# A macaron block with 4-bit weights: down scales by gather, last products by token halves, the residual added in PSUM, query rows by DMA

## The chip, the cores and the metric

The kernel runs on the 8 cores of one Trainium2 chip, with the same program on each. A core takes one half of the tokens of one of the 4 sequences as its own, and reads the whole sequence of 256 tokens. No core talks to another. The time is that of the slowest core, in microseconds (us). Lower is better.

## The reference

A block of three parts: a quantized feed-forward layer with half weight, attention, and the same feed-forward layer again. What is computed, cut to what matters:

```python
def _dequant(qw, qz, sc, g_idx):
    # W[i,j] = sc[g[i],j] * (wq[i,j] - (zq[g[i],j] + 1)); wq, zq are 4-bit numbers, 8 in a word
    return sc[g_idx] * (wq - zq[g_idx])

def ffn(x, ...):                                   # HIDDEN 512, INTER 1376, groups of 128 rows
    w_gu = _dequant(qweight_gu, qzeros_gu, scales_gu, g_idx_gu)        # 512 x 2752, 4 groups
    gate, up = split(x @ w_gu)
    w_d = _dequant(qweight_down, qzeros_down, scales_down, g_idx_down) # 1376 x 512, 10 groups
    return (silu(gate) * up) @ w_d

def attn(x):                                       # 32 heads of 16, one shared key and value head
    q, k, v = split(x @ Wqkv)
    s = where(causal, q @ k.T / 4 + slope[head] * (pos_k - pos_q), -1e30)
    return softmax(s) @ v @ Wo

x = x + 0.5 * ffn(layernorm(x))
x = x + attn(layernorm(x))
x = x + 0.5 * ffn(layernorm(x))
```

The index lists `g_idx` are inputs, so the group of a weight row is looked up and not assumed.

## The kernel before

Every engine has its own instruction list, written out by hand in one block per engine; semaphores are the only order between them. There is no scheduler. The stages are these.

**Start.** x, constants, scales and zeros are loaded; SyncE (SP) issues most transfers. VectorE makes one-hot rows of the groups, TensorE transposes them into selectors, ScalarE copies these. TensorE also runs dummy products (`stay_warm`, L1131) so as not to stand idle. VectorE computes the layer norm (`rstd_of_root`, L711; `xn_tile`, L751), TensorE transposes it (`transposes`, L1049).

**First feed-forward, for all 256 tokens.** It runs over 11 slices j of 128 inner rows (the last has 96). Each weight is a sum of two float32r parts, `hi` and `lo`, and so is each activation; a product is three matmuls (hi hi, lo hi, hi lo). For slice j:
- the gate and up weights: TensorE spreads the scales into a bank (`spread_scales`, L1067, units u = 2j and 2j+1), VectorE multiplies the nibbles in place (`gu_scale`, L774), ScalarE rounds to hi (`gu_high`, L556), VectorE subtracts (`gu_low`, L781). These run one slice ahead of the products.
- TensorE: `gate_up(j, g)` (L1099, 12 matmuls each for gate and up), `less_zeros` (L1112), later `down(j)` (L1122, 6 matmuls of 128x512), two slices behind.
- the inner values: ScalarE `silu`, VectorE `h_mul` (L802), ScalarE `h_high` (L577), VectorE `h_low` (L807).
- the down weights: SP loads the words, each row eight times over, into `raw_d` (3 buffers); VectorE shifts and masks (`d_unpack`, L786); GpSimd subtracts the zeros (`down_sub`, L450), which it had gathered by row index from DRAM (`gather_zeros`, L462, 3 buffers `zd`); TensorE spreads the scales (`spread_down_scales`, L1077) into a bank; VectorE multiplies (`d_scale`, L794); ScalarE rounds (`d_high`, L565); GpSimd subtracts (`down_low`, L454). `down(j)` waits for `d_lo` of slice j.

GpSimd's list in slice order is `down_sub(j+1)`, `down_low(j)`, `gather_zeros(j+4)`; `down_sub(j+1)` waits for `h_low(j)`.

**Attention.** x is updated from the two accumulation banks (L913), normed (L923), transposed (L1203), projected (L1211). One-hot products lay out the query rows of 8 pairs m (`select(m)`, L1226 and L1228), ScalarE and VectorE copy them to `qp` (L621, L936). Then come scores, maxima, shifted scores, exponentials, values, and the output projection (`project`, L1312).

**Second feed-forward, for the core's own 128 tokens.** VectorE adds x to the projection (L989), takes the moments (L694), subtracts the mean (L998); TensorE transposes (L1369) and multiplies with the weights kept in SBUF (L1392, L1418).

The waits around the change, in the code before:

```python
            def down_sub(j):
                pool.wait_ge(dw_ok, j + 1)
                if j >= 1:
                    pool.wait_ge(h_lo, j)
                pool.wait_ge(zd_in[j % NR], 16 * (j // NR + 1))
```

## Time and profile before

| | us |
|---|---|
| median of 3 runs | 150.66 (150.41 to 151.96) |
| the profiled execution, its own time | 151.4 |
| its span on the slowest core (core 3) | 149.6 |
| spans of the 8 cores | 148.2 to 149.6 |
| TensorE busy in the span | 137.3 |
| VectorE | 97.7 |
| ScalarE | 61.8 |
| GpSimd | 51.4 |

A span runs from the first to the last instruction of a core. Busy times come from one profiled execution; TensorE's are of pipelined instructions, whose modelled lengths overlap, so the distance between two starts tells more than a length. The granted TensorE clock was 1.00 of full speed on core 3.

### The profile page before, as it was taken

To read this page: it belongs to the slowest core of one execution; us is meant where nothing else is said; L and a number is where in the kernel's file an instruction comes from. 1 tells how busy PE (TensorE), PEld (TensorE's weight loads), DVE (VectorE), ACT (ScalarE), POOL (GpSimd) and SP (SyncE) were. 2 spreads that over 40 slices of the span, in tenths; PEclk is the share of its full clock that TensorE was granted. 3 is DMA by queue.
4 is the path that set the end of the run, shared out by engine and by line. 5 is a ranking of instruction groups with operands and counts; after the bars stand their busy time and mean duration, and the time that the engine had idled before them with its cause. 6 is when DMAs were issued, how large, how long until landed. Compare 5 with 4: busy or idle time off the path is not lost.

```text
span 149.6 us, 2768 instructions; the slowest of 8 cores (148.2 to 149.6 us)
## 1 busy us (share of the span) xinstructions
PE 137.3 (92%) x1072; PEld 110.9 (74%) x1072; DVE 97.7 (65%) x198; ACT 61.8 (41%) x129; POOL 51.4 (34%) x60
## 2 busy tenths in 40 slices
PE   6989958769999999999999799999799899999992
PEld 2446947759999989999974778875456378889992
DVE  6899679999979999976548226896436560221312
ACT  4255354254455165524450725469956010221110
POOL 8131603997678668725872900000000000000000
PEclk9999999999999999999999999999999999999999
DMA  7649990257446335411729000000000000000002
GB/s 126 150 107 238 230 267 15 36 122 165 123 119 112 86 84 91 112 65 24 276 56 220 11 20 0 4 0 0 4 0 4 0 0 4 0 0 0 0 0 70
DMA packets 6471, 11.01 MB, mean 74 GB/s; under 512 B 1003, under 2 KB 2691, under 8 KB 6455
## 3 DMA queue, kind: packets, MB, share of 16 engines
q1 hardware_dynamic: 5315, 7.88, 20.4%
q0 software_dynamic: 864, 2.82, 9.9%
q8 instruction: 8, 0.13, 0.4%
q10 hardware_dynamic: 280, 0.14, 0.3%
q14 instruction: 4, 0.03, 0.1%
HBM read 10.33 MB, written 0.35 MB: 71 GB/s over the span
## 4 chain that ended last, share of the span: by engine, by line
PE 74%; DVE 11%; ACT 6%; DMA 4%; issue 3%; SPq 1%; DVEq 0%; ACTq 0%
PE bank L1099 15%; PE bank L1392 10%; PE bank L1122 9%; PE bank L1418 5%; DMA x<-x 4%; PE bank L1131 4%; PE bank L1067 3%; PE bank L1303 3%; ACT qp L631 3%; PE bank L1211 3%; PE bank L1312 2%; PE bank L1259 2%; PE bank L1286 2%; DVE w_gu L781 1%; PE bank L1077 1%
## 5 line engine op out<-in xcount | busy, mean ns | idle before, releaser
L1099 PE MATMUL bank<-xt,w_gu 128*128 128x256 f32 (+1 forms) x240 | 31.7, 283 | 0.8 <-ACT sil L571 0.8
L1099 PEld LDWEIGHTS bank<-xt,w_gu 128*128 128x128 f32 (+1 forms) x240 | 30.7, 188 | 1.4 <-ACT w_gu L556 0.9
L450 POOL TENSOR_TENSOR raw_d<-raw_d,zd 128x512 int32<-128x512 int32 (+1 forms) x11 | 14.7, 1337 | 17.7 <-issue 10.2
L1122 PE MATMUL bank<-w_d,hs 128*128 128x512 f32 (+1 forms) x66 | 16.7, 393 | 0.0
L1392 PE MATMUL bank<-w_gu,xt 128*128 128x512 f32 (+1 forms) x72 | 16.4, 377 | 0.2 <-ACT xt L665 0.2
L1131 PE MATMUL bank<-idle_b 128*128 128x512 bf16 x55 | 14.9, 423 | 1.3 <-POOL idle_b L429 1.3
L454 POOL TENSOR_TENSOR w_d<-wf,w_d 128x512 fp32r<-128x512 f32 (+1 forms) x11 | 14.3, 1299 | 1.8 <-ACT w_d L565 1.8
L1392 PEld LDWEIGHTS bank<-w_gu,xt 128*128 128x128 f32 x72 | 13.0, 188 | 2.4 <-ACT xt L665 0.5
L781 DVE TENSOR_TENSOR w_gu<-bank,w_gu 128x512 fp32r<-128x512 f32 (+1 forms) x22 | 13.9, 673 | 0.6
L774 DVE TENSOR_TENSOR bank<-raw,bank 128x512 f32<-128x512 uint8 (+1 forms) x22 | 14.0, 676 | 0.3 <-PE bank L1067 0.2
L565 ACT CAST w_d<-wf 128x512 fp32r<-128x512 f32 (+1 forms) x11 | 6.8, 621 | 17.4 <-DVE wf L794 17.4
L1122 PEld LDWEIGHTS bank<-w_d,hs 128*128 128x128 f32 (+1 forms) x66 | 11.8, 188 | 2.1
L462 POOL DMA_INDIRECT zd<-down_zero_rows,gdi x11 | 11.0, 1003 | 5.8 <-issue 5.1
L556 ACT CAST w_gu<-bank 128x512 fp32r<-128x512 f32 (+1 forms) x20 | 11.4, 576 | 2.0 <-DVE bank L774 1.8
L1131 PEld LDWEIGHTS bank<-idle_b 128*128 128x128 bf16 x55 | 5.6, 107 | 8.6 <-issue 2.9
L1067 PE MATMUL bank<-sz_sp,sel_gu 72*128 72x256 f32 (+2 forms) x44 | 9.0, 289 | 1.2 <-DVE w_gu L781 1.2
L1030 DVE SCALAR_TENSOR_TENSOR h<-bank,rstd,sil 128x512 f32<-128x512 f32 (+1 forms) x3 | 2.1, 695 | 11.1 <-PE bank L1400 8.1
L577 ACT CAST hs<-hf 128x256 fp32r<-128x256 f32 (+1 forms) x11 | 4.5, 406 | 11.8 <-PE bank L1122 9.4
L1067 PEld LDWEIGHTS bank<-sz_sp,sel_gu 72*128 72x128 f32 (+1 forms) x44 | 7.0, 188 | 3.0 <-DVE w_gu L781 2.2
L786 DVE TENSOR_SCALAR raw_d<-raw_d,cp 128x512 int32<-128x512 int32 (+1 forms) x11 | 8.6, 780 | 0.0
L1418 PE MATMUL bank<-w_d,ht 128*128 128x256 f32 (+1 forms) x66 | 8.3, 282 | 0.0
L946 DVE TENSOR_REDUCE nm<-bank 128x2 f32<-128x512 f32 (+1 forms) x12 | 7.5, 684 | 1.1 <-PE bank L1259 1.1
(161 smaller groups left out, 233.4 us busy)
## 6 DMA issues: line engine op xcount, KB each, us to landing
raw_d<-qw_d SPq DMA_DIRECT2D x10, 256.0 KB
w_at<-w_qkv SPq DMA_DIRECT2D x1, 1088.0 KB, 6.8
w_out<-w_o SPq DMA_DIRECT2D x4, 256.0 KB, 5.1
x<-x SPq DMA_DIRECT2D x2, 256.0 KB, 4.2
raw<-qw_gu SPq DMA_DIRECT2D x2, 256.0 KB
raw<-qw_gu SPq DMA_DIRECT2D x2, 240.0 KB
raw<-qw_gu SPq DMA_DIRECT2D x2, 128.0 KB, 4.9
mask_f<-masks SPq DMA_DIRECT2D x1, 256.0 KB, 8.5
```

The source lines that it names most:

```text
L450: nc.gpsimd.tensor_tensor(q, q, zd[0:jw(j), j % NR, :], ALU.subtract).then_inc(d_q, 1)
L454: nc.gpsimd.tensor_tensor(w_d[0:jw(j), j, 1, :], wf[0:jw(j), j % 2, :], w_d[0:jw(j), j, 0, :].bitcast(F32), ALU.subtract).then_inc(d_lo, 1)
L462: nc.gpsimd.indirect_dma_start(zd[0:jw(j), j % NR, :], None, z_rows_dram, row).then_inc(zd_in[j % NR], 16)
L556: nc.scalar.copy(weights(0, u), product(u)).then_inc(gu_hi, 1)
L774: nc.vector.tensor_tensor(w, q, w, ALU.mult).then_inc(gu_w, 1)
L781: nc.vector.tensor_tensor(weights(1, u), product(u), weights(0, u).bitcast(F32), ALU.subtract).then_inc(gu_lo, 1)
L1067: ins = nc.tensor.matmul(product(u)[:, k, :, :], sel[:, 2 * h + k, :], rows[:, :, cols(j)], start=True, stop=True)
L1099: nc.tensor.matmul(out, w_gu[:, j, a, k, g, 0:jw(j)], xt[:, b, k, :], start=(i == 0 and k == 0), stop=False)
L1122: ins = nc.tensor.matmul(acc[n][:, :], hs[0:jw(j), j % 2, a, n * P:(n + 1) * P], w_d[0:jw(j), j, b, :], start=(j == 0 and q == 0), stop=(j ...
L1131: nc.tensor.matmul(idle_bank[:, :], idle_b[:, 0:P], idle_b[:, :], start=True, stop=True)
L1392: nc.tensor.matmul(out[:, 0:n * P].rearrange("p (j n) -> p j n", n=P), xt[:, b, k, 0:P], w_gu[:, first:first + n, a, k, g, :], start=((a, ...
L1418: ins = nc.tensor.matmul(acc2[n][:, 0:D // 2], ht[0:jw(j), j, a, :], w_d[0:jw(j), j, b, half], start=(j == 0 and q == 0), stop=(j == NJ - ...
```

## The change

The change has four parts, and new places for steps on every engine.

1. **Down scales.** The scales are copied beside the zeros in DRAM, and one gather of 4 KB rows brings zeros and scales of a slice to `zs` (3 buffers). The selectors and products for the down scales (`down_selectors`, `spread_down_scales`, `sd_p`, `sel_d`) are gone, and `d_scale` reads its scale from SBUF. The freed bank makes `scale_ps` four banks, so `spread_scales` runs a unit further ahead. The group sums move to a bank of `acc`, and before two products of slice 0.
2. **Order of the down steps.** `down_sub(j)` for j up to LATE = 4 waits for `h_low(j)` and `d_scale(j-1)`; later ones wait for `d_scale(j-1)`. `hs` has a third buffer. The loading order changes, and the masks are rounded by ScalarE in place of VectorE.
3. **The last down products.** `down(j, halves)`: the last three slices are done for the first 128 tokens, then for the other 128. The update, moments and norm of the first half are issued before those of the second. The dummy products there are 9, 3 and 1 in place of 20.
4. **Attention.** `select` runs for 4 pairs in place of 8; the query rows of two groups are moved by 12 small DMAs, 6 of SP and 6 of GpSimd. The core's own x goes into the projection's bank as two float32r products with an identity (`own_tokens`), so the moments and the mean's subtraction read that bank, and ScalarE copies it to `x2` for the end.

```diff
@@ sync
-            sp_.dma_start(bulk[:, :], t["bulk"]).then_inc(bulk_in, 16)
...
-            load_raw(1)
-            sp_.wait_ge(sz_zero, 1)
+            sp_.wait_ge(sz_zero, 2)
...
+            sp_.wait_ge(zd_ok, 1)
+            zeros = bass.AP(zs_dram.tensor, 0, [[2 * D, G_D], [D // 8, 8], [1, D // 8]])
+            sp_.dma_start(zeros, zdi[:, :]).then_inc(zd_out, 16)
+            load_raw(1)
...
             load_raw_d(0)
+            load_raw(2)
             load_raw_d(1)
             load_raw_d(2)
...
             for j in range(NR, NJ):
                 load_raw_d(j)
+                if j == NR:
+                    sp_.dma_start(mask_f[:, :], t["masks"]).then_inc(mask_in, 16)
+                    load_raw(3)
...
+            sp_.wait_ge(q_hi, 2)
+            for h in range(2):
+                sp_.dma_start(*moved_rows(0, h, 0, 0)).then_inc(q_rows[0], 16)
+                sp_.dma_start(*moved_rows(0, h, 0, 2)).then_inc(q_rows[0], 16)
+            sp_.wait_ge(q_lo, 2)
+            for h in range(2):
+                sp_.dma_start(*moved_rows(0, h, 1, 1)).then_inc(q_rows[0], 16)
@@ gpsimd
+            pool.dma_start(bulk[:, :], t["bulk"]).then_inc(bulk_in, 16)
             nc.gpsimd.memset(idle_b[:, :], 0.0).then_inc(idle_ok, 1)
...
                 pool.wait_ge(dw_ok, j + 1)
-                if j >= 1:
-                    pool.wait_ge(h_lo, j)
-                pool.wait_ge(zd_in[j % NR], 16 * (j // NR + 1))
+                if j <= LATE:
+                    pool.wait_ge(h_lo, j + 1)
+                if 1 <= j <= LATE:
+                    pool.wait_ge(d_w, j)
+                if j >= LATE + 2:
+                    pool.wait_ge(d_w, j)
+                pool.wait_ge(zs_in[j % NR], 16 * (j // NR + 1))
...
-            def gather_zeros(j):
+            def gather(j):
                 if j >= NR:
-                    pool.wait_ge(d_q, j - NR + 1)
+                    pool.wait_ge(d_w, j - NR + 1)
...
+            pool.wait_ge(q_hi, 2)
+            for h in range(2):
+                pool.dma_start(*moved_rows(1, h, 0, 0)).then_inc(q_rows[1], 16)
+                pool.dma_start(*moved_rows(1, h, 0, 2)).then_inc(q_rows[1], 16)
...
+            nc.gpsimd.tensor_copy(own[:, 0, :], x[:, 0, :]).then_inc(own_hi, 1)
+            pool.wait_ge(own_hi, 1)
+            nc.gpsimd.tensor_tensor(own[:, 1, :], x[:, 0, :], own[:, 0, :].bitcast(F32), ALU.subtract).then_inc(own_lo, 1)
@@ vector
-                dve.wait_ge(d_s, j + 1)
                 dve.wait_ge(d_q, j + 1)
...
-                                               in1=scale_d_ps[0:jw(j), :], op0=ALU.subtract, op1=ALU.mult).then_inc(d_w, 1)
+                                               in1=zs[0:jw(j), j % NR, D:2 * D].bitcast(F32), op0=ALU.subtract, op1=ALU.mult).then_inc(d_w, 1)
...
+            update(0)
+            for _ in rstd_of_root(2, (0,)):
+                pass
+            update(1)
+            newton = rstd_of_root(3, (1,))
+            next(newton)
+            xa_norm(0)
+            for _ in newton:
+                pass
+            xa_norm(1)
...
-            st.did(nc.vector.tensor_tensor(x2[:, :], x[:, 0, :], y_bank[:, :], ALU.add))
-            st.wait()
-            moments(0, x2[:, :])
+            moments(0, y_bank[:, :])
@@ tensor
+            for n in range(2):
+                for j in (NJ - 3, NJ - 2, NJ - 1):
+                    down(j, (n,))
...
-            stay_warm(20)
             for n in range(2):
+                stay_warm((9, 3)[n])
                 pe.wait_ge(xn_ok, n + 3)
...
+            def own_tokens():
+                pe.wait_ge(own_lo, 1)
+                pe.wait_ge(max_ok, N1)
+                for a in range(2):
+                    nc.tensor.matmul(y_bank[:, :], ident_r[:, :], own[:, a, :], start=(a == 0), stop=False)
```

On GpSimd, around slices 3 to 6, stood this before (`raw_d<-raw_d,zd` is `down_sub`, `w_d<-wf,w_d` is `down_low`, the DMA is the gather):

```order
L450 TENSOR_TENSOR raw_d<-raw_d,zd 128x512
L454 TENSOR_TENSOR w_d<-wf,w_d 128x512
L462 DMA zd<-down_zero_rows,gdi 128x512
L450 TENSOR_TENSOR raw_d<-raw_d,zd 128x512
L454 TENSOR_TENSOR w_d<-wf,w_d 128x512
L462 DMA zd<-down_zero_rows,gdi 128x512
```

In the changed kernel the rows from `down_sub(4)` to `down_sub(7)` are these:

```order
L473 TENSOR_TENSOR raw_d<-raw_d,zs 128x512
L485 DMA zs<-down_zero_and_scale_rows,gdi 128x1024
L477 TENSOR_TENSOR w_d<-wf,w_d 128x512
L473 TENSOR_TENSOR raw_d<-raw_d,zs 128x512
L485 DMA zs<-down_zero_and_scale_rows,gdi 128x1024
L473 TENSOR_TENSOR raw_d<-raw_d,zs 128x512
L485 DMA zs<-down_zero_and_scale_rows,gdi 128x1024
L477 TENSOR_TENSOR w_d<-wf,w_d 128x512 x2
L473 TENSOR_TENSOR raw_d<-raw_d,zs 128x512
```

The gather now stands between a slice's subtraction and the `down_low` of the slice before it, and `down_low(4)` stands behind `down_sub(5)`, `gather(7)`, `down_sub(6)` and `gather(8)`.

On VectorE a slice of the loop's first half reads like this in the changed kernel (slice 2; L816 `gu_scale`, L823 `gu_low`, L843 `h_mul`, L828 `d_unpack(2)`, L835 `d_scale(1)`, L848 `h_low(2)`):

```order
L816 TENSOR_TENSOR bank<-raw,bank 128x512 x2
L823 TENSOR_TENSOR w_gu<-bank,w_gu 128x512 x2
L843 TENSOR_TENSOR hf<-sil,bank 128x256
L828 TENSOR_SCALAR raw_d<-raw_d,cp 128x512
L835 SCALAR_TENSOR_TENSOR wf<-raw_d,zs 128x512
L848 TENSOR_TENSOR hs_third<-hf,hs_third 128x256
```

Before, `d_scale` opened a slice and `d_unpack` stood one slice earlier; now both stand between `h_mul` and `h_low`.

On TensorE the end of the first feed-forward was this before (slice 10's products, all the down products that are left, dummies):

```order
L1099 MATMUL bank<-xt,w_gu 96x256 x12
L1112 MATMUL bank<-x_55,sz_sp 96x256
L1122 MATMUL bank<-w_d,hs 128x512 x18
L1131 MATMUL bank<-idle_b 128x512 x20
L1203 MATMUL bank<-cp,xn 128x128 x8
```

In the changed kernel it is this:

```order
L1138 MATMUL bank<-x_55,sz_sp 96x256
L1148 MATMUL bank<-w_d,hs_third 128x512 x3
L1148 MATMUL bank<-w_d,hs 128x512 x6
L1148 MATMUL bank<-w_d,hs_third 128x512 x3
L1148 MATMUL bank<-w_d,hs 128x512 x6
L1159 MATMUL bank<-idle_b 128x512 x9
L1209 MATMUL bank<-cp,xn 128x128 x4
L1159 MATMUL bank<-idle_b 128x512 x3
L1209 MATMUL bank<-cp,xn 128x128 x4
```

The first 9 of the 18 down products are now those of the first 128 tokens, slices 8, 9 and 10.

## Rows read from the trace of the kernel before

**Rows 1.** The chain of waits: start us, us, what; slice 4, and later stage ends.

```profile
39.16 0.24 PE bank L1067 x2
39.40 0.23 PE bank L1077
39.63 1.43 PE bank L1099 x12
41.06 0.12 PE bank L1112
...
42.97 1.39 PE bank L1122 x6
...
73.93 4.11 PE bank L1122 x18
...
84.03 3.84 PE bank L1211 x32
```

**Rows 2.** Timeline of the start: start us, us, engine, line, operation, [idle before].

```profile
8.29 2.32 PE L1131 MATMUL bank<-idle_b 128*128 128x512 bf16 x10
...
9.24 1.27 POOL L474 TENSOR_TENSOR sd_p<-sd_raw,sd_p 10x512 fp32r<-10x512 f32 x1 [2.69 <-ACT sd_p L536]
...
9.36 1.17 DVE L711 SCALAR_TENSOR_TENSOR rstd<-nwt,rstd 128x2 f32<-128x2 f32 x1
...
11.36 0.42 PEld L1049 LDWEIGHTS bank<-cp,xn 128*128 128x128 f32 x4 [1.24 <-DVE xn L751]
```

**Rows 3.** Timeline of VectorE, slice 0: the correction of the group sums.

```profile
16.75 1.10 PE L1084 MATMUL bank<-xt,onehot 128*36 128x256 f32 x8
...
19.25 0.42 DVE L879 SCALAR_TENSOR_TENSOR x<-bank,x 4x256 fp32r<-4x256 f32 x1 [1.83 <-ACT x L587]
```

**Rows 4.** Timeline of GpSimd and VectorE, slice 1: both use the port they share.

```profile
25.70 0.55 DVE L786 TENSOR_SCALAR raw_d<-raw_d,cp 128x512 int32<-128x512 int32 x1
...
26.23 0.96 POOL L462 DMA_INDIRECT zd<-down_zero_rows,gdi  x1 [0.27 <-POOL raw_d L450]
...
27.09 2.95 DVE L786 TENSOR_SCALAR raw_d<-raw_d,cp 128x512 int32<-128x512 int32 x1
...
27.21 1.29 POOL L450 TENSOR_TENSOR raw_d<-raw_d,zd 128x512 int32<-128x512 int32 x1
...
28.46 1.29 POOL L454 TENSOR_TENSOR w_d<-wf,w_d 128x512 fp32r<-128x512 f32 x1
```

**Rows 5.** Timeline of VectorE, slice 4.

```profile
40.04 0.68 DVE L794 SCALAR_TENSOR_TENSOR wf<-raw_d,bank 128x512 f32<-128x512 int32 x1
...
40.64 1.29 DVE L774 TENSOR_TENSOR bank<-raw,bank 128x512 f32<-128x512 uint8 x2
...
43.19 0.41 DVE L802 TENSOR_TENSOR hf<-sil,bank 128x256 f32<-128x256 f32 x1
...
43.52 0.65 DVE L786 TENSOR_SCALAR raw_d<-raw_d,cp 128x512 int32<-128x512 int32 x1
```

**Rows 6.** Timeline, slice 5: unpacking gate and up words beside GpSimd.

```profile
45.23 0.77 DVE L764 TENSOR_SCALAR raw<-raw,cp 128x960 int32<-128x960 int32 x1
45.45 1.71 POOL L450 TENSOR_TENSOR raw_d<-raw_d,zd 128x512 int32<-128x512 int32 x1 [1.52 <-issue]
```

**Rows 7.** The tile zd: time from a gather's issue to its landing.

```profile
DMA to landing us min/median/max: 4.0/5.5/7.3
```

**Rows 8.** Timeline: attention's start, a group of maxima, and the end.

```profile
87.90 0.38 ACT L614 ACTIVATE q_hi_lo<-bank 128x256 fp32r<-128x256 f32 x1 [1.34 <-PE bank L1211]
...
97.39 1.89 DVE L946 TENSOR_REDUCE nm<-bank 128x2 f32<-128x512 f32 x3 [0.26 <-PE bank L1259]
...
117.16 2.10 PE L1131 MATMUL bank<-idle_b 128*128 128x512 bf16 x9
...
117.36 0.69 DVE L989 TENSOR_TENSOR x<-x,bank 128x512 f32<-128x512 f32 x1 [1.46 <-PE bank L1312]
...
119.76 0.66 PE L1369 MATMUL bank<-cp,xn 128*128 128x128 f32 x4 [0.50 <-DVE xn L998]
```

More of the change, by code:

```diff
@@ L191, in macaron_block @@
     q_hi_lo = place("q_hi_lo", [P, 2, 4 * P], F32R, 4)
+    at[0] -= 2 * 4 * P * 4
+    own = place("own", [P, 2, D], F32R, 4)
     mts = place("mts", [2 * PART, 2, P], F32, 4)
@@ L279, in macaron_block @@
         sel_done = sem("queries_selected")
+        q_rows = [sem(f"query_rows_moved{n}") for n in range(2)]
         qp_ok = sem("query_rows_ready")
@@ L1157, in _ @@
             transposes(1)
[L1158 to L1159 removed]
+            for u in range(2, 4):
+                spread_scales(u)
+            stay_warm(3)
             pe.wait_ge(xt_hi, 2)
[L1161 removed]
             for half in range(2):
```

384 lines of the change are left out of this document (176 added, 208 removed).

## The prediction

> **What bounds the kernel now.** I read the chain of waits first. From slice 3 on it is TensorE alone. In slice 4 it holds two spreads of scales (0.24 us), the spread of down scales (0.23), 12 gate matmuls (1.43) with the zero correction (0.12), the same for up, two spreads (0.23) and a down product (1.39) [rows 1]: 2 x 0.24 + 0.23 + 2 x (1.43 + 0.12) + 1.39 = 5.2 us a slice. The up product of slice 4 ends at 42.97 - 0.23 = 42.74, that of slice 10 at 73.93, and the down products end at 73.93 + 4.11 = 78.04 [rows 1]. The start has other bounds: VectorE, and the port that it shares with GpSimd. The timelines show what that costs. A two-element operation took 1.17 us because it stood beside a GpSimd subtraction of 1.27 that began just before it [rows 2]. An unpack of down words took 2.95, until two GpSimd subtractions in a row were over (28.46 + 1.29 = 29.75, and the unpack ended at 30.04) [rows 4]. One that met a single subtraction ended at 26.25, just as the gather behind it began [rows 4]. So the unpack ends about 0.28 after GpSimd does.
>
> **The change, part by part.** I write times of the first feed-forward in the clock of the trace of before, as if its transposes began at 11.36 as they did [rows 2], and add what happens ahead of them as a term of its own.
>
> **Term 1, the start.** The stall of 1.0 us (1.17 for what costs about 0.2) is gone with the GpSimd operation, and x is issued first. VectorE would be ready over 1 us sooner. TensorE is not: before, its dummies and selector transposes ended at 8.29 + 2.32 = 10.61 [rows 2]. Now 18 dummies stand in one run; four of them, at 2.32 / 10 = 0.23, take 0.9 where 11 transposes at about 0.12 took 1.3. That gives 10.2. GpSimd now issues the bulk load ahead of the memset that TensorE waits for: nothing to 0.96 (an issue of a gather [rows 4]) less a memset that is a quarter as long. So 10.2 to 11.0; I take 10.7, which is 0.65 before 11.36. **-0.65** (-1.15 to -0.35).
>
> **Term 2, the first feed-forward.** TensorE alone would gain: 11 spreads of 0.23 to 0.4 go, the slice falls to 5.0. But `down(j)` waits for `d_lo(j)`, and I follow that.
>
> The group sums stand 1.1 earlier (eight products and a spread less ahead of 16.75), and the correction came 2.5 after their start [rows 3], so it comes at 18.15, with 0.45 to the next. Then `gu_scale` 0.65, ScalarE's rounding 0.65, `gu_low` 0.65, `d_unpack` 0.33, 0.33 for `h_mul`, 0.4 on ScalarE, 0.4 for `h_low` and the hand-overs: `h_low(0)` ends at 22.1. A slice on VectorE costs 43.19 - 40.64 = 2.55 for gate and up weights, 0.33 for `h_mul`, 0.60 to 0.68 for `d_scale` [rows 5], 0.33 for an unpack that meets nobody, 0.4 for `h_low`; the long unpack of gate and up words 0.73 [rows 6]. So `h_low(1)` ends at 22.1 + 2.55 + 0.73 + 0.33 + 0.33 + 0.62 + 0.40 = 27.1.
>
> Now GpSimd: `down_sub(j)` waits for `h_low(j)`, and `down_low(j-1)` stands behind it and a gather: 1.30 + 0.16 + 0.96 + 1.30 [rows 4] and 0.1 of gaps and start, 3.8 us. So `d_lo(0)` comes at 30.9, while TensorE, whose weights of slice 2 were ready at 22.1 + 2.55 = 24.65, has finished that slice at about 27.8 and stands 3 us. Up of slice 3 ends at 30.9 + 1.39 + 3.12 = 35.4. From here there is a loop of two engines: the unpack of slice j+1 is ready 2.9 after `h_low(j)`, when `down_low` holds the port, and goes on at 3.8 + 0.28; `d_scale` 0.62 and `h_low` 0.4 follow: **5.1 us a slice**, where TensorE alone would take 5.0. So `h_low` of slices 2, 3, 4 ends at 32.2, 37.3 and (with the second long unpack, 0.72, and the 0.42 by which that once lengthened GpSimd's subtraction [rows 6], 1.71 for 1.29) 43.2, and `d_lo` of 1, 2, 3 comes at 36.0, 41.5, 47.0. Up of slices 4, 5, 6 ends each time 1.39 + 3.12 after that: 40.5, 46.1, 51.5.
>
> Then the order changes. `d_scale(4)` and `d_scale(5)` follow `h_low(5)`, which waits for an unpack blocked by `down_low(3)` and `down_sub(5)` in a row, until 48.3. `d_scale(5)` ends at 50.2; then `down_sub(6)` to 51.8, `gather(8)` to 53.0, `down_low(4)` to 54.3. TensorE wants it at 51.5 + 0.47 = 52.0, and stands 2.3 us. Up of slice 7 ends at 58.8 (before: 42.74 + 3 x 5.2 = 58.4). From slice 7 on `d_lo(j)` has two slices to come, and TensorE sets the pace: 5.0 a slice, without the last spreads 4.5, up of slice 10 at 73.3.
>
> At the end `down_sub(10)` waits for `d_scale(9)` (70.8), and `down_low(9)` behind it holds the port until 73.5, so `d_scale(10)`, whose two inputs are now both in SBUF, waits: 74.1, `d_lo(10)` 76.1, `h_low(10)` 76.5. Three half products (0.69), then nine (2.1): 79.3, for 78.04 before. **+1.3.** Bounds: GpSimd never waited for, 11 slices at 5.0 on VectorE's start: -8; one more delay of each kind (a stall of 0.5 at five slices): +4.
>
> That `d_scale` waits is taken from the two-element operation, which has two SBUF inputs too [rows 2]; every `d_scale` of before had one in PSUM. If it does not wait, the end comes 0.75 sooner. The Trainium skill (SBUF — State Buffer, "Who interferes with whom") says that a VectorE instruction with two SBUF inputs contends with a GpSimd instruction that reads SBUF, and that whoever is first holds the port for its whole instruction. By that rule moving the scales from PSUM to SBUF puts 11 more operations in reach of GpSimd; the trace agrees in the 1.17 us of the two-element operation.
>
> **Term 3, from the last down product to the projection.** Before, 84.03 - 78.04 = 6.0 [rows 1]. Now the first half's update, moments and root are done while the second half's products run: `update(0)` starts at D - 2.1 and its chain (0.69 + 0.69 + 1.0) ends at D + 0.35. Then for the second half 0.69 + 0.69, aggregation and variance 0.35, the first norm 0.5 (it covers the root), two steps 0.35, the second norm 0.5, its transposes 0.5, half a copy 0.4 and a dummy: D + 4.7. **-1.3** (-0.7 to -2).
>
> **Term 4, attention.** Four selects of four matmuls at 0.12 go, but VectorE's maxima (1.89 / 3 = 0.63 each [rows 8]) set most of the pace; I find 0.55 for the sixth maximum and what follows. Against it: the query rows. GpSimd may issue from 88.3 on [rows 8], six times 0.96 + 0.16, so to 95.0, and with the least landing time of a gather, 4.0 [rows 7], they are there at 99.0. The tenth scores want them at 97.7 (98.3 less 0.55). 1.3 late, but only the twelfth scores lead on to the second shifted scores, and those come at 100.6 as before. GpSimd's split of x also stands in VectorE's way once. The identity products (two of 0.23) stand where TensorE waits for ScalarE's rows of maxima. **0** (-0.55 to +1.5).
>
> **Term 5, the second norm.** The addition of 0.69 [rows 8] goes from the path. But nine dummies run until 117.16 + 2.10 = 119.26, and the transposes began at 119.76 [rows 8]: **-0.45** (to -0.7). ScalarE's copy of the bank lies beside TensorE's products, and the transfers that SP is moved past are wanted later than they land. The masks' rounding moves to a ScalarE that is 41% busy: nothing; without that cover 0.8.
>
> Sum: -0.65 + 1.3 - 1.3 + 0 - 0.45 = **-1.1 us**. The profiled execution took 151.4 for a span of 149.6, and stands 0.7 above the median; so it would be 150.3 there, and **149.6** against the median of 150.66.
>
> **The rivals.**
> *The port costs less.* If VectorE's unpack gets in between GpSimd's operations, `h_low(2)` comes 0.7 sooner, the pair of subtractions at slice 5 doesn't add 1.2, and the end isn't held: the same steps give 77.1 for 79.3. For it: one unpack did get in ahead of a gather [rows 4]. Against: it lost to back-to-back operations in the next row. 147.4. If GpSimd is faster than its rows or `d_lo(0)` comes early, more of the 8 us is won: 146.
> *A gather lands late: slower.* `gather(6)` is issued at 44.7 and `down_sub(6)` wants it at 50.5. Half of its bytes took 4.0 to 7.3, 5.5 in the middle [rows 7]. From 5.8 on it delays `down_low(4)`, and TensorE with it. At 5.5 + 4.0 = 9.5 it is 3.7 late, of which about 3.2 stay: 152.8. The words of slice 5, wanted 4.3 after their issue, would do the same. For it: the bytes of a gather double. Against: with half the bytes none took long enough to matter by more than 1.5 us. The Trainium skill (DMA: Bandwidth & Descriptors, "Anatomy of one DMA") gives about 2.0 us and the bytes at 436 GB/s for such a DMA; as an estimate from that page, 0.5 MB would land in 3.2 us, and this rival would not come. The 4.0 us of the fastest row speaks for a slower one.
> *Query rows late.* At 5.5 to landing in place of 4.0 the last scores come 1.5 later: 151.1.
> *The start does nothing, TensorE's gaps remain:* term 1 and 3 at their weak ends give 150.5, within the forecast's own range.
>
> **How the numbers follow.** Forecast case 0.45, its own range 148.3 to 150.9. Port costs less 0.28 (146 to 148.5). Gather or words late 0.17 (151.5 to 154). Query rows late 0.10 (150.5 to 152). A tenth lies below 146.2 or so, and less than a tenth above 152.7: the range is 146.2 to 152.7. A measurement of this kernel can tell about 1% from no change, 149.15 to 152.2 here. Faster by more: 0.28 and a third of the forecast case, 0.43. Slower by more: most of the late gathers and a little of the query rows, 0.15 with 0.03: 0.18. Within 1%: 0.39.
>
> **What would show it.** In the changed profile: TensorE idle of 3 us before `down(0)` and of 2.3 before `down(4)`, put down to GpSimd's `w_d`; `h_low` 5.1 apart in slices 2 to 4; unpacks of over 1 us; `d_scale(10)` stretched; the first transposes at 10.4 to 11.0; 4.7 from the last down product to the projection. It is wrong if the first loop is bound by TensorE from slice 2 on, if a gather or words are waited for, or if TensorE starts late.

## The result, and the profile after

The changed kernel takes 157.75 us in the median (155.98 to 165.87), where the kernel before took 151.31 on the same chip: a ratio of **1.038, 95% interval 1.020 to 1.057**. The forecast was 149.6, with a range to 152.7. Its profiled execution took 157.61 for a span of 155.8 us on the slowest core; before it was 151.4 for 149.6. Ratios leave out the executions in a slower state, as the one of 165.87, in which the cores of one die had a granted clock of 0.81 to 0.87.

The first thing to read is the list of cores, which was even before (148.2 to 149.6 us, clock 0.988 to 1.000). Span and mean granted clock of two cores of after:

```profile
core 4: 155.8 us, clock 0.956
core 5: 151.5 us, clock 0.986
```

The page's rows of the clock and of the DMA engines' share, in 40 slices of 3.9 us, show where: near 34, near 60 and near 85 us the 9s give way.

```profile
PEclk9999999978999985899998799999999999999999
DMA  4434999599243486423805601300000000000001
```

TensorE by stretches on core 4 (start and end, us, busy, granted clock, share of the DMA engines, GB/s):

```profile
32.00:34.00 2.00, 1.76 (x6) 0.78 0.99 203
34.00:37.00 3.00, 3.00 (x16) 0.58 0.98 211
37.00:57.00 20.00, 17.36 (x125) 1.00 0.48 143
57.80:63.00 5.20, 5.20 (x18) 0.50 0.56 202
63.00:81.00 18.00, 17.96 (x126) 0.98 0.41 129
82.70:89.00 6.30, 6.30 (x21) 0.73 0.70 168
```

0.50 is the lower of the two levels, 1.2 GHz in place of 2.4. Each such stretch follows a wait. But not every such wait is followed by one: ahead of `down(4)` all eight cores waited 2.40 to 2.44 us, and from its start to that of `down(5)` it took 5.03 us on cores 0 and 5, 6.4 to 6.5 on four cores and 7.8 on cores 2 and 4. Core 5 and core 4:

```profile
56.96 1.61 PE L1148 MATMUL bank<-w_d,hs 128*128 128x512 f32 x6 [2.41 <-POOL w_d L477]
...
61.99 1.55 PE L1148 MATMUL bank<-w_d,hs_third 128*128 128x512 f32 x6
```

```profile
57.77 2.90 PE L1148 MATMUL bank<-w_d,hs 128*128 128x512 f32 x6 [2.41 <-POOL w_d L477]
...
65.53 1.56 PE L1148 MATMUL bank<-w_d,hs_third 128*128 128x512 f32 x6
```

The timeline where the first one arises (start, us, engine, line, operation; in brackets the idle time before it and what ended it), to be held against [rows 4]:

```profile
25.80 0.81 DVE L806 TENSOR_SCALAR raw<-raw,cp 128x1024 int32<-128x1024 int32 x1 [2.23 <-DMA raw<-qw_gu]
...
27.00 1.69 PE L1124 MATMUL bank<-xt,w_gu 128*128 128x256 f32 x12 [1.94 <-DVE hf L843]
...
27.86 0.42 DVE L848 TENSOR_TENSOR hs<-hf,hs 128x256 fp32r<-128x256 f32 x1
...
28.41 1.28 POOL L473 TENSOR_TENSOR raw_d<-raw_d,zs 128x512 int32<-128x512 int32 x1 [4.75 <-DVE hs L848]
...
29.85 0.95 POOL L485 DMA_INDIRECT zs<-down_zero_and_scale_rows,gdi  x1 [0.15 <-issue]
...
30.82 1.27 POOL L477 TENSOR_TENSOR w_d<-wf,w_d 128x512 fp32r<-128x512 f32 x1
31.07 1.32 DVE L828 TENSOR_SCALAR raw_d<-raw_d,cp 128x512 int32<-128x512 int32 x1
...
32.24 0.93 PE L1148 MATMUL bank<-w_d,hs 128*128 128x512 f32 x3 [2.96 <-POOL w_d L477]
```

VectorE stands 2.2 us for the words of slices 3 to 6 (issued from 12.84 on), with `h_mul(1)` behind it. `h_mul(1)` frees the bank of slice 2's up product, which so begins at 27.00 (some expectations below call this the wait ahead of slice 2's gate). How long the loads of words to the tile `raw` took to land, before and after:

```profile
DMA to landing us min/median/max: 4.8/5.1/5.5
```

```profile
DMA to landing us min/median/max: 4.2/6.4/12.3
```

Then comes the chain that was forecast, subtraction, gather, low part: 28.28 to 32.09, 3.8 us, and TensorE waits 2.96 ahead of `down(0)`. What stood behind the wait ahead of `down(4)`, and the last down products up to the projection (against 1.6 for such a product or gate in this view at 2.4 GHz, and 78.04 to 84.03 in [rows 1]):

```profile
60.46 2.76 PE L1124 MATMUL bank<-xt,w_gu 128*128 128x256 f32 x12
...
82.69 0.93 PE L1148 MATMUL bank<-w_d,hs 96*128 96x512 f32 x3 [1.73 <-DVE hs L848]
...
84.17 2.62 PE L1148 MATMUL bank<-w_d,hs 128*128 128x512 f32 x6
...
91.49 1.72 PE L1219 MATMUL bank<-xa,w_at 128*128 128x128 f32 x13 [0.30 <-DVE xa L966]
```

The start and the second norm, which answer to [rows 2] and [rows 8] (in the chain of waits the last transposes begin at 126.08, which the table takes):

```profile
10.68 0.66 PE L1085 MATMUL bank<-cp,xn 128*128 128x128 f32 x4 [0.40 <-DVE xn L793]
...
123.97 2.11 PE L1159 MATMUL bank<-idle_b 128*128 128x512 bf16 x9
125.93 0.66 PE L1381 MATMUL bank<-cp,xn 128*128 128x128 f32 x4
```

| stretch | before | after | difference | forecast |
|---|---|---|---|---|
| to the first transposes | 11.36 | 10.68 | -0.68 | -0.65 |
| to the end of the last down product | 66.7 | 76.1 | **+9.4** | +1.3 |
| to the projection | 5.99 | 4.70 | -1.29 | -1.3 |
| attention (to 117.34, 124.13) | 33.31 | 32.64 | -0.67 | 0 |
| to the transposes of the second norm | 2.42 | 1.95 | -0.47 | -0.45 |
| the rest | 29.84 | 29.72 | -0.12 | 0 |

They add up to +6.2, the difference of the spans of the two slowest cores.

### The profile page after: what moved, and what is told of

It reads as the page before. It is cut to its first block, busy times and chain, and to the rows that moved or that the text cites. A ratio compares the mean times of both kernels' runs of the same rounds, so it can differ in the third digit from the quotient of the medians.

```text
span 155.8 us, 2705 instructions; the slowest of 8 cores (151.5 to 155.8 us)
## 1 busy us (share of the span) xinstructions
PE 137.4 (88%) x1032; PEld 110.3 (71%) x1032; DVE 97.5 (63%) x195; ACT 59.9 (38%) x127; POOL 54.6 (35%) x68
## 3 DMA queue, kind: packets, MB, share of 16 engines
q0 software_dynamic: 1776, 5.88, 14.7%
## 4 chain that ended last, share of the span: by engine, by line
PE 56%; DMA 11%; DVE 9%; POOL 8%; issue 5%; ACT 5%; SPq 4%; DVEq 0%; POOLq 0%; ACTq 0%
PE bank L1124 11%; PE bank L1404 10%; PE bank L1148 9%; DMA raw<-qw_gu 8%; PE bank L1430 5%; POOL raw_d L473 4%; PE bank L1159 3%; PE bank L1311 3%; DMA bulk<-bulk 3%; POOL w_d L477 2%; ACT qp L671 2%; PE bank L1219 2%; DVE nm L986 2%; POOL zs L485 2%; PE bank L1327 2%
## 5 line engine op out<-in xcount | busy, mean ns | idle before, releaser
L1124 PE MATMUL bank<-xt,w_gu 128*128 128x256 f32 (+1 forms) x240 | 34.3, 297 | 2.8 <-DVE hf L843 1.9
L1124 PEld LDWEIGHTS bank<-xt,w_gu 128*128 128x128 f32 (+1 forms) x240 | 33.3, 203 | 4.3 <-DVE hf L843 2.1
L473 POOL TENSOR_TENSOR raw_d<-raw_d,zs 128x512 int32<-128x512 int32 (+1 forms) x11 | 14.6, 1329 | 26.7 <-DVE hs L848 9.8
L1148 PEld LDWEIGHTS bank<-w_d,hs 128*128 128x128 f32 (+1 forms) x48 | 10.0, 220 | 10.3 <-issue 5.1
L823 DVE TENSOR_TENSOR w_gu<-bank,w_gu 128x512 fp32r<-128x512 f32 (+1 forms) x22 | 13.9, 673 | 1.0 <-ACT w_gu L586 0.4
L816 DVE TENSOR_TENSOR bank<-raw,bank 128x512 f32<-128x512 uint8 (+1 forms) x22 | 13.9, 673 | 0.3 <-PE bank L1101 0.2
L485 POOL DMA_INDIRECT zs<-down_zero_and_scale_rows,gdi x11 | 10.7, 975 | 7.2 <-issue 4.7
L828 DVE TENSOR_SCALAR raw_d<-raw_d,cp 128x512 int32<-128x512 int32 (+1 forms) x11 | 9.8, 900 | 1.0 <-DMA raw_d<-qw_d 0.9
L835 DVE SCALAR_TENSOR_TENSOR wf<-raw_d,zs 128x512 f32<-128x512 int32 (+1 forms) x11 | 8.5, 779 | 1.5 <-POOL raw_d L473 1.5
L843 DVE TENSOR_TENSOR hf<-sil,bank 128x256 f32<-128x256 f32 (+1 forms) x11 | 4.6, 417 | 7.1 <-PE bank L1138 7.1
L1430 PEld LDWEIGHTS bank<-w_d,ht 128*128 128x128 f32 (+1 forms) x66 | 8.0, 189 | 0.0
L680 ACT ACTIVATE pt<-bank 128x512 f32<-128x512 f32 x12 | 6.7, 599 | 3.3 <-PE bank L1294 3.2
```

What stands on the lines that cost most here:

```text
L473: nc.gpsimd.tensor_tensor(q, q, zs[0:jw(j), j % NR, 0:D], ALU.subtract).then_inc(d_q, 1)
L485: nc.gpsimd.indirect_dma_start(zs[0:jw(j), j % NR, :], None, zs_dram, row).then_inc(zs_in[j % NR], 16)
L816: nc.vector.tensor_tensor(w, q, w, ALU.mult).then_inc(gu_w, 1)
L823: nc.vector.tensor_tensor(weights(1, u), product(u), weights(0, u).bitcast(F32), ALU.subtract).then_inc(gu_lo, 1)
L828: nc.vector.tensor_scalar(words, words, cp[0:jw(j), C_SHD:C_SHD + 1], 15, ALU.logical_shift_right, ALU.bitwise_and).then_inc(dw_ok, 1)
L1124: nc.tensor.matmul(out, w_gu[:, j, a, k, g, 0:jw(j)], xt[:, b, k, :], start=(i == 0 and k == 0), stop=False)
```

## Experiments

Theory A: TensorE's waits, made by GpSimd's order and late words, each cost a second time through the clock. Rivals: B, the doubled gathers or the later issue of SyncE's loads (transfers late); C, GpSimd and VectorE on the shared port are the bound, so that the order doesn't matter; D, the clock falls for another reason. Zero products add nothing to the result. Each ratio is to before on the same chip.

**The waits filled, nothing else (e1).** Eight zero products stand ahead of slice 2's gate as well.

```diff
+                    fill({2: 13, 4: 3, 6: 10}.get(j, 0), j == 2)
                     down(j - 2)
+            fill(7)
             for n in range(2):
```

> The changed kernel, with TensorE's long waits of the first feed-forward filled by products with zeros, which add nothing: 8 ahead of slice 2's gate, 13 ahead of down(0), 3 ahead of down(2), 10 ahead of down(4), 7 ahead of the last down products (0.21 us each). What it waits for stays as it is. Theory A, the idle stretches cost a second time, since the products behind them run at the lower clock: the waits stay where they are (down(0) starts at 32.2, down(4) at 57.8), but down(0), down(4) take 1.39 us again and not 2.1 and 2.9, the granted clock is at least 0.985 on every core, and the time falls from 157.75 by 3.5 to 5.5 us, to 152.3 to 154.3. Rival D, the clock falls for another reason (the transfers, or the products of this stage themselves): the clock stays at 0.95 to 0.97 and the time at 157 to 158.5. Rival E, the loss is in the late inputs alone: down(0) and down(4) as long as with theory A, but later ones wait as much more, since VectorE and GpSimd are the bound: 156.5 to 158.

Measured: 155.99 us, ratio 1.024 (1.015 to 1.034). Core 3, the slowest of the profiled execution:

```profile
59.61 1.61 PE L1148 MATMUL bank<-w_d,hs 128*128 128x512 f32 x6 [0.26 <-POOL w_d L477]
61.06 1.60 PE L1124 MATMUL bank<-xt,w_gu 128*128 128x256 f32 x12
```

`down(4)` and the gate behind it take 1.61 and 1.60 in place of 2.90 and 2.76. From the start of `down(4)` to that of `down(5)` it is 5.03 to 5.04 us on all eight cores. All cores are at 0.988 or above in the profiled execution, and the median span over the cores of the compared runs falls from 153.8 to 150.9. D is out: TensorE filled, with the same transfers, keeps its clock. The time fell less than A said (152.3 to 154.3), and its interval overlaps the one of the changed kernel (1.020 to 1.057), so that the median time by itself shows little. Two things held it up. On the slowest core (154.3) slice 0's down words were late: slice 1's up product waited 2.37 us, where no filling stood. And the zero products outlasted the wait. Core 3, GpSimd's low part and what follows on TensorE:

```profile
32.58 1.28 POOL L477 TENSOR_TENSOR w_d<-wf,w_d 128x512 fp32r<-128x512 f32 x1
```

```profile
32.84 2.98 PE L1165 MATMUL bank<-idle_b 128*128 128x512 bf16 x13
35.47 1.74 PE L1148 MATMUL bank<-w_d,hs 128*128 128x512 f32 x6
```

The weights were there at 33.86 and `down(0)` began at 35.47, 1.6 us later (1.9 on core 0, 0.5 on core 4).

**Low parts first (e3), and the words earlier (e2, e4).** e3 puts `down_low` ahead:

```diff
+                if j >= 1:
+                    down_low(j - 1)
                 down_sub(j)
                 gather(j + 2)
-                if j >= 1:
-                    down_low(j - 1)
```

and, for slices 5 on, each `down_low` ahead of the gather. e2 issues `load_raw(1)` and `load_raw(2)` right behind `load_raw(0)`; e4 has both edits.

> The changed kernel, with GpSimd's low part of the down weights of the slice before ahead of the subtraction and the gather (and ahead of the gather from slice 5 on): nothing is taken away. Theory A: the chain from h_low(j) to the low part is 1.3 us in place of 3.8, TensorE's wait ahead of down(0) falls from 3.0 to under 1 us and that ahead of down(4) from 2.4 to under 0.5, the products behind them run at the full clock, and the time falls to 152.5 to 155. Rival C, GpSimd's total work and VectorE behind its port is the bound: what the low parts gain, the subtractions and d_scale lose, the waits move to VectorE's d_scale, 156.5 to 159.

> The changed kernel, with SyncE's loads of the words of slices 1 to 6 issued right behind those of slice 0, where its queue stands from 2.98 to 6.34 us anyway, in place of 8.75 and 12.84. Theory A: the words of slices 3 to 6, which VectorE waited 2.2 us for at 25.8, are there by 16, the unpack starts near 23.5 and slice 2's gate at 24.9 to 25.2 in place of 27.0; what follows is 1.9 us earlier, and if the shorter idle time keeps the clock, down(0) and slice 3's gate give back up to 1.8 more: 154.0 to 156.0. Rival B, these transfers are not what sets the stage (the first down products wait for GpSimd's chain and it for its gather): down(0) at 32 as before, 157 to 158. If the words take bandwidth from the bulk and the second tokens, the first transposes start after 10.7, by 0.5 us or more.

> Both: the words early and the low parts first. Theory A: first transposes to last down product takes 67.5 to 70 us (76.1 in the changed kernel, 66.7 before), clock at least 0.985 on every core, 149.5 to 152.5. Rivals B and C: no better than the better one of the two by themselves, above 154.

e3: 153.37 us, ratio **1.012 (1.006 to 1.018)**, the largest step of all. In its slowest core:

```profile
30.46 1.29 POOL L473 TENSOR_TENSOR raw_d<-raw_d,zs 128x512 int32<-128x512 int32 x1
30.65 1.62 PE L1148 MATMUL bank<-w_d,hs 128*128 128x512 f32 x6 [0.22 <-POOL w_d L477]
...
47.53 2.76 PE L1148 MATMUL bank<-w_d,hs 128*128 128x512 f32 x6 [1.75 <-POOL w_d L477]
50.09 2.04 PE L1124 MATMUL bank<-xt,w_gu 128*128 128x256 f32 x12
```

The wait ahead of `down(0)` is 0.22 in place of 2.96. C is out: the same instructions in another order save some 4 us (1.038 to 1.012 of before). Two long waits are left on this core, both for late down words: 2.11 us ahead of slice 1's up product, and the 1.75 us ahead of `down(3)` shown here, and again the products behind them run at 1.2 GHz.

e2: 157.41 us beside 152.03 for before, no gain. Its slowest core shows why:

```profile
13.69 0.97 PE L1101 MATMUL bank<-sz_sp,sel_gu 8*128 8x256 f32 x4 [1.43 <-DMA sz_sp<-parts]
```

The early words stand in the queues ahead of the small spreads of scales, which start the whole stage, and slice 2's products come later instead of earlier: the gate at 28.12 for 23.28, the up product at 29.75 for 27.00. e4: 153.87, ratio 1.013 (1.009 to 1.018), no better than e3. I expected 2 to 4 us less: my price for the words took their wait for all of their effect.

**Words right behind those of slices 1 and 2 (e7).**

```diff
             load_raw(1)
+            load_raw(2)
             sp_.wait_ge(sz_hi, 1)
```

> The low parts first, and the words of slices 3 to 6 issued right behind those of slices 1 and 2, ahead of the three spreads of scaled zeros (and so of the first down words): they land before 22, VectorE's wait of 2 us for them goes, slice 2's gate starts near 22.5 in place of 25. The spreads go out 1.6 us later (11.6 to 13.7) and land by 17.5, when the zeros' product of slice 0 wants them at 17.9; if they land later, the wait moves there. Expected: 1 to 2 us faster than with the order alone, near 1.000 of before. Rival: the wait moves to the spreads or to the first down words and gather (the loads made even earlier gained nothing for that reason): no change from 1.012.

153.1 us, ratio 1.016 (1.006 to 1.027): the rival, no change from 1.012. The spreads of the scaled zeros are now the late ones:

```profile
22.14 0.77 PE L1138 MATMUL bank<-x,sz_sp 72*128 72x256 f32 x2 [4.04 <-DMA sz_sp<-parts]
```

**Order and filled waits (e8).** e3 with 8, 2, 7 and 7 zero products ahead of slice 2's gate, `down(0)`, `down(4)` and the last products.

> The low parts first, and zero products in the waits that are left: 8 ahead of slice 2's gate, 2 ahead of down(0), 7 ahead of down(4), 7 ahead of the last down products. Theory A, what is left over before is the lower clock on some cores behind idle stretches (0.964 to 0.977 on three of eight): every core at 0.988 or more, the slowest core's span falls by 1.5 to 2 us, ratio 0.995 to 1.003. Rival: the products put in cost as much as they save (24 x 0.21 = 5.0 us of TensorE's time, of which 1 to 2 us don't fit in the waits), no change from 1.012.

151.87 us, ratio **1.005 (1.001 to 1.010)**, between what I expected and the rival; no core under 0.988 in the profiled execution. But the cores lie apart, in two groups: cores 2, 4 and 6 end at 145.0 to 145.1 us, the other five at 148.1 to 149.1.

```profile
core 0: 149.1 us, clock 1.000
core 2: 145.1 us, clock 1.000
```

What sets them apart begins with transfers. VectorE, slice 0's down words on core 0:

```profile
21.35 0.49 DVE L828 TENSOR_SCALAR raw_d<-raw_d,cp 128x512 int32<-128x512 int32 x1 [1.94 <-DMA raw_d<-qw_d]
```

and on core 2:

```profile
20.03 0.48 DVE L828 TENSOR_SCALAR raw_d<-raw_d,cp 128x512 int32<-128x512 int32 x1 [0.59 <-DMA raw_d<-qw_d]
```

From the first transposes to the end of the last down product core 2 takes 75.78 - 10.87 = 64.9 us, 1.8 less than before, and core 0 79.73 - 10.83 = 68.9. Of these 4.0 us the rows above make 1.3. Slice 4's down words, waited for 2.19 us on core 0 and 0.55 on core 2, make 1.0 more, and the wait ahead of slice 10's down product (1.52 for 0.48) another 1.0. The time is that of the slowest core.

**Unpacks behind `h_low` (e9, and e10 with filled waits).**

```diff
-                if j == 0:
-                    d_unpack(0)
-                if j == 1:
-                    unpack_words(2)
...
                 h_low(j)
+                if j == 0:
+                    d_unpack(0)
+                if j == 1:
+                    unpack_words(2)
```

> The low parts first, and VectorE's unpack of slice 0's down words and of the words of slices 3 to 6 each moved behind the h_low of their slice (where the kernel before has the latter), so that words that come late hold up neither h of slice 0 nor h of slice 1; nothing is taken away. Theory B', what is left on the cores that end last (148 to 149 with the waits filled, where the cores whose words came in time end at 145.0) is VectorE standing in a queue behind late transfers with h_mul behind it: the wait ahead of slice 2's gate falls from 1.3 to 2.3 to under 0.6 us on each core, and it gains 1 to 2 us over the order alone (1.012 of before), 0.998 to 1.005. Rival: late words are late for their own users too (scales of slice 3, first subtraction), the wait moves to the scaled weights of slice 3 or to down(0): 1.008 to 1.014.

> The same with zero products in the waits that were left (3 ahead of slice 2's gate, 2 ahead of down(0), 7 ahead of down(4), 7 ahead of the last). Theory A with B': all cores as the three that had no late words before (145.0), with up to 1 us more on the worst one, 0.980 to 0.992 of before, the clock at 0.988 or more on every core. Rival: the slowest core stays at 148 to 149 with a wait in another place, 1.000 to 1.005.

e9: ratio 1.025 (1.016 to 1.034); e10: 1.021 (1.012 to 1.030). Both missed, on the wrong side. Slice 0's down words are late for their new place too, and now slice 2's weights stand behind them:

```profile
22.50 0.49 DVE L828 TENSOR_SCALAR raw_d<-raw_d,cp 128x512 int32<-128x512 int32 x1 [2.08 <-DMA raw_d<-qw_d]
```

**Half the bytes of the gathers (e6, e14), and the issue order of before for one load (e13).** e6 is e3, and e14 is e8, with gathers of the zeros alone; the scales are left out (1.0 in their place). e13 is e8 with `load_raw(1)` behind `load_raw(0)`.

```diff
-                nc.gpsimd.indirect_dma_start(zs[0:jw(j), j % NR, :], None, zs_dram, row)
+                nc.gpsimd.indirect_dma_start(zs[0:jw(j), j % NR, 0:D], None, zs_dram, row)
```

> The kernel with the low parts first, but each gather fetches the zeros alone (half the bytes, as in the kernel before); the scales are left out (1.0 stands in their place in the same buffer, so that d_scale reads what it read). Theory B, the doubled rows load the queues and bring the words of slices 3 to 6 late: those are there by 22.5 or before, the wait of 2.1 us ahead of slice 2's gate goes, and it is 1.5 to 3 us faster than with the doubled rows (153.4, or 1.01 of before), 0.990 to 1.000 of before. Rival: the queues are full of the words, the down words and the mask's rows anyway, the wait falls by under 1 us, and the ratio stays over 1.003.

> The kernel with the low parts first and the waits filled, with the zeros gathered alone (the scales left out, 1.0 in their place). Theory B2, the doubled gathers make the transfers of slices 0 to 2 late on the cores that end at 148 to 149: no core waits over 0.5 us for down words or words, all near 145 to 146, 0.980 to 0.990 of before. Rival: at most 0.3% better than with the doubled rows (1.005), since the loads that SyncE sends between 12 and 17 us fill the queues by themselves.

> The kernel with the low parts first and the waits filled, with the words of slices 1 and 2 issued right behind those of slice 0 as in the kernel before, so that the first down words and the words of slices 3 to 6 go out 1.2 us earlier (11.0 and 11.6). Theory B1, the late issue makes them late: the waits of 0.6 to 2 us for the down words of slice 0 shrink on the late cores, 1 to 1.5 us gained, 0.995 to 1.000 of before. Rival: the same bytes stand in the same queues and the spreads of the scales stand behind them (as with both loads early: 1.4 us of wait ahead of the first spread, the first transposes 0.9 later): 1.005 or worse.

e6: ratio 1.005 (0.999 to 1.010), against 1.012 (1.006 to 1.018) with the doubled rows, above the 0.990 to 1.000 that I expected: the wait of 2.11 us for down words ahead of slice 1's up product is gone in its slowest core, and it may be worth 0.7%, but the intervals overlap. e14: 152.0 us (149.04 to 153.77) beside 150.70 for before, a spread too wide to tell: inconclusive. e13: 153.06 beside 150.70, no better than e8, as its rival said. Which transfer makes the others late (the doubled rows, or what SyncE sends from 12 us on) stays open.

**The tail of the change on the kernel before (e5, e16), and its parts (e11, e15).** e5 and e16 are the kernel before with all of the change behind the first ten slices' products, and none of it ahead:

```diff
             for n in range(2):
                 for j in (NJ - 3, NJ - 2, NJ - 1):
                     down(j, (n,))
```

with the third slot of `h`, the norm by halves, the query rows by DMA and x in the projection's bank. e11 has the halves and the first norm alone, e15 attention and the second norm alone.

> The kernel before, with everything of the change from the last down products on (the last three down products by halves of tokens with a third slot for h, the first norm by halves, query rows of two groups by DMA, own tokens added in the projection's bank), and its own start, scales through TensorE and order of the first feed-forward. If the terms 3 to 5 of the prediction are worth by themselves what the two traces show (1.29, 0.67 and 0.47 us), it is 2.4 us faster than before: ratio 0.984, first transposes at 11.4, last down product to projection 4.7. Rival: the third slot and the halves only paid in the changed kernel's order, since here the last h_low comes late behind d_scale(10) and the down products of slice 8 and 9 can't fill the wait: 0.5 to 1 us faster (0.993 to 0.997).

> The kernel before with the whole tail (halves, norm, attention, second norm) once more in five rounds, as the best version so far: 0.984 to 0.990 of before (it gave 0.989 with an interval of 0.981 to 0.998). If halves and attention add up, it is the product of the part alone (0.998) and that of the attention part alone; if it is lower than that by 0.003 or more, one helps the other.

> The kernel before with the last three down products by halves, the third slot for h, and the first norm by halves alone; attention and second norm as before. If the saving from the last down product to the projection is what the two traces show (1.29 us), 0.989 to 0.993 of before, with 4.7 us there in place of 6.0. Rival: it came from the moved query rows and the order of the changed kernel, the distance stays at 5.5 us or more, 0.996 to 1.000.

> The kernel before with the attention part alone: query rows of two groups moved by DMA, four selecting products and their copies dropped, own tokens added in the projection's bank, second norm read from it. If terms 4 and 5 are worth what the two traces show (0.67 and 0.47 us), 0.992 of before, 0.990 to 0.995. Rival: the moved rows only came in time because the halves let the queries be ready earlier, or the saved products were hidden: 0.996 to 1.002.

e5: 149.43 us, ratio 0.989 (0.981 to 0.998), between what I expected and the rival. e16: 149.2, **0.990 (0.986 to 0.994)**: faster than both kernels. e11: 0.998 (0.993 to 1.003), e15: 0.997 (0.994 to 1.001), by themselves no change that can be told, and both in their rivals' ranges and not in mine. Their product, 0.995, lies above 0.990 but within the intervals. The spans say more: over the cores of the compared runs the median is 147.6 with e11, 147.1 with e15 and 146.2 with e16, beside 148.2 for the kernel before in each of the three comparisons: -0.6, -1.1 and -2.0. And e11 shows what the halves give at the full clock:

```profile
76.07 1.55 PE L1143 MATMUL bank<-w_d,hs 128*128 128x512 f32 x6
...
82.71 1.49 PE L1238 MATMUL bank<-xa,w_at 128*128 128x128 f32 x11 [0.30 <-DVE xa L947]
```

from 77.62 to 82.71, 5.09 us and not 4.7.

**The tail and the bulk load from GpSimd's queue (e12).**

```diff
+            pool.dma_start(bulk[:, :], t["bulk"]).then_inc(bulk_in, 16)
             nc.gpsimd.memset(idle_b[:, :], 0.0).then_inc(idle_ok, 1)
```

(and the line taken from SyncE's queue).

> The kernel before with the whole tail of the change (0.989 of before by itself) and with the scales and zeros loaded from GpSimd's queue at its start, ahead of the clears, in place of SyncE's. If term 1 is the place in the queues, the two token loads go out 0.5 us earlier, first transposes at 10.7 to 11.0 in place of 11.1 to 11.4, and it gains 0.3 to 0.6 us more: 0.985 to 0.988. Rival: the start is held by the down selectors on TensorE and ScalarE and the clears, not by the tokens, or the scales land later (4.6 us from issue by that queue) and hold the chain of scaled zeros: no gain, 0.988 to 0.992.

151.43 us, ratio 1.003 (1.000 to 1.007): worse than the rival's 0.988 to 0.992, and 1.4% lost against e5. The first use of the bulk in e12 (core 1):

```profile
6.75 0.37 DVE L884 TENSOR_SCALAR zb<-bulk,cp 88x16 int32<-88x16 int32 x2 [0.84 <-DMA bulk<-bulk]
```

and in e5 (core 7):

```profile
4.78 0.36 DVE L884 TENSOR_SCALAR zb<-bulk,cp 88x16 int32<-88x16 int32 x2
```

2.0 us later, and the first transposes at 12.61 for 11.13.

**One more wait filled (e17, e18).** In e16 the slowest core, 3, is the one that waited longest ahead of slice 1's spread of down scales:

```profile
26.89 0.79 PE L1131 MATMUL bank<-sd_p,sel_d 72*128 72x512 f32 x1 [2.39 <-DVE wf L845]
27.48 2.76 PE L1153 MATMUL bank<-xt,w_gu 128*128 128x256 f32 x12
...
30.25 2.76 PE L1153 MATMUL bank<-xt,w_gu 128*128 128x256 f32 x12
```

beside core 0:

```profile
25.86 0.50 PE L1131 MATMUL bank<-sd_p,sel_d 72*128 72x512 f32 x1 [1.47 <-DVE wf L845]
26.19 1.59 PE L1153 MATMUL bank<-xt,w_gu 128*128 128x256 f32 x12
```

0.92 us more of wait, then 2.3 us more for slice 2's gate and up products; the core ends at 148.5 us for 146.2. e17 is e5 with seven zero products in that wait, e18 the kernel before with them.

> The kernel before with the whole tail, and 7 zero products (1.5 us) in TensorE's wait ahead of slice 1's spread of down scales. Theory A: the wait of 1.5 to 2.4 us is filled to under 1 us, slice 2's gates take 1.60 us on every core, the slowest core ends at 146.3 to 147 in place of 148.5, and the time is 0.976 to 0.984 of before. Rival: the slowest core is set by what it waited for (the late down words), not by the clock: 0.988 to 0.991 as without the products.

> The kernel before, with those 7 zero products alone. Theory A: in the traces of before no core showed a clock under 0.988, so that most runs gain nothing, and those with one late core 1 to 2 us: 0.993 to 0.999. Rival: the products delay the spread where the wait is under 1.5 us: 1.000 to 1.004.

e17: 149.64 us, 0.989 (0.984 to 0.994); e18: 150.87, 1.001 (0.996 to 1.005). Both came out as their rivals. In the profiled executions no core's mean clock is under 0.999 with e17 and under 0.998 with e18, but over all runs e17 still has two core spans in 96 with a clock under 0.98 (e16 two in 48), and the time is that of e16 and of before. So filling this wait is not shown to gain anything.

## Why the prediction was wrong

**Term 2 failed**, in two steps. Its mechanism was right: the order of GpSimd's three operations, 3.8 us from `h_low(j)` to `d_lo(j-1)` (3.81), TensorE waiting 3 us ahead of `down(0)` (2.96) and 2.3 ahead of `down(4)` (2.41), `d_scale(10)` held (1.78 us for 0.68). One link of it was not: I had `h_low` of slices 2 to 4 set by VectorE and GpSimd alone, 5.1 and then 5.9 us apart. It came 6.96 and 5.88 apart, as `h_mul(3)` stood for TensorE's up product (1.13 us on core 6, whose clock was high there), so that what TensorE lost behind `down(0)` passed on to the whole chain:

```profile
38.52 0.42 DVE L843 TENSOR_TENSOR hf<-sil,bank 128x256 f32<-128x256 f32 x1 [2.66 <-PE bank L1138]
```

Low parts first, from 1.038 to 1.012, shows that this order is most of what the change lost by. It is not all: the tail of the change alone gives 0.990, so some 2% of loss is left in the first feed-forward, and which transfer or operation makes it stays open.

The first step that failed is the silent one that a wait costs what it lasts. I took 1.39 us for `down(0)` and 5.0 a slice behind each wait, from rows of the slowest core of before, whose clock was at 2.4 GHz there, and whose longest wait of TensorE in that stage was 1.48 us:

```profile
27.22 0.50 PE L1077 MATMUL bank<-sd_p,sel_d 72*128 72x512 f32 x1 [1.48 <-DVE wf L794]
```

The other cores of the same trace had the warning. Core 5 of before:

```profile
25.92 0.80 PE L1077 MATMUL bank<-sd_p,sel_d 72*128 72x512 f32 x1 [1.48 <-DVE wf L794]
26.51 2.77 PE L1099 MATMUL bank<-xt,w_gu 128*128 128x256 f32 x12
```

The same wait, and a gate of 2.77 us in place of 1.6. It cost no time there: the three cores that kept the clock (2, 3 and 7) waited 1.2 us for VectorE at 33 us, and core 5 did not, and e18, with that wait filled, is no faster.

In the changed kernel the cores of one execution give the price. From the start of `down(0)` to that of `down(4)` core 4 takes 25.53 us, and core 6, where `down(0)` took 1.61, takes 24.01. From the start of `down(4)` to the end of the last down product core 4 takes 29.02, and core 5, which kept its clock, 25.21. So the lower clock cost core 4 1.5 + 3.8 = **5.3 us**. (From the stretches above, one less the clock times the length, with 1.1 for the last down products, it comes to an estimate of 5.8.) That it is the clock, and the waits that bring it down, e1 shows. The Trainium skill (TensorE: Matmul & The Clock Gate, "HAM oscillation — how this bites in real kernels") describes waits for transfers after which the clock starts low again. The trace agrees that it falls behind a wait, with 2.90 us for six products behind 2.41 us of wait, and 1.61 behind 0.26 in e1; but the waits here are shorter and for another engine, and 2.41 us on core 5 left the clock high.

The second is the clock time of `h_low(1)`: the words of slices 3 to 6 came 12.3 us after their issue, so it ended at 28.28 and not at 27.1 - 0.7 = 26.4: **1.9 us**. That was the rival "a gather or words late", with 0.17, but I had looked for it at slice 5, where 4.3 us are left, and had not gone through the loads that SyncE now sends 1.6 us later (from 12.84 on, before from 11.22 on). With it `down(0)` began 2.0 us late: at 32.24, for 30.9 - 0.7. The steps between were 0.6 short up to `down(4)` (24.01 for 54.3 - 30.9) and 0.2 short behind it (25.21 for 25.0). 1.3 + 2.0 + 5.3 + 0.8 = 9.4, as measured.

**Term 1** came as forecast, 10.68 for 10.7, with the stall gone, but by some luck: TensorE had ended its dummies at 10.28 and stood 0.40 us for VectorE's norm, so VectorE, which I had expected to be ready before TensorE, came last. The bulk load's new queue is not shown to be part of the gain: in e12, where the selectors are still there, it costs 1.5 us. **Term 3** met its number by luck. 4.70 us is measured in a core whose last products ran at the lower clock, and so covered more of the first half's norm. At the full clock it is 5.06 to 5.09 (e11, e5, and core 5 of the changed kernel: 82.17 to 87.25): -0.9, not -1.3. **Term 4** was 0 and measured -0.67, inside its bounds; the query rows were in time. **Term 5** is right.

The rival in which the port costs less did not come: the unpack at 31.07 is held for 1.32. The range ended at 152.7 since it had one delay of each kind and no price for what follows a delay.

## What to carry to other kernels

A wait of TensorE is to be priced twice: what it lasts, and what the products behind it may lose at 1.2 GHz. Here the same 2.4 us of wait at `down(4)` cost nothing more on two cores, 1.4 to 1.5 us on four and 2.7 to 2.8 on two, and as the slowest core decides, it is priced by the worst. The second price is paid only where TensorE sets the pace behind the wait; in the kernel before it did not. Read every core of a trace and not only the slowest: the cores of before showed the lower clock already. On an engine that feeds TensorE, put the operation that TensorE waits for ahead of those that only prepare the next slice: that order alone was worth 2.6% here. Before a load is moved in a queue, list what is queued behind it: of the three earlier places for the words two (e2, e7) made something smaller and more urgent late, and the third (e13) gained nothing.
